# Three projection banks, and the scan one step further behind, in a fused Mamba2 block

**Trace summary.** The page is one execution under the profiler, slowest core; times in us unless marked ns, Lnnn a source line. Parts: engine busy times, 40 slices in busy tenths (PEclk is TensorE's granted clock), DMA queues, the critical chain, the costliest instruction groups (busy, mean ns, idle before and its releaser), DMA issues.

```text
span 411.6 us, 8323 instructions; the slowest of 8 cores (405.7 to 411.6 us)
## 1 busy us (share of the span) xinstructions
PE 356.0 (86%) x2849; PEld 262.6 (64%) x2849; DVE 317.9 (77%) x751; ACT 220.8 (54%) x491; POOL 133.1 (32%) x129
## 2 busy tenths in 40 slices
PE   8898887887997997996996987998789889999993
PEld 4795566776786675874774775666563435776760
DVE  2671788898997897989998898898897398585443
ACT  4861648759667567676657458348440056152110
POOL 0430365444563453453542454245211000100000
PEclk9989999899998998999997899799699899999997
DMA  7998938487499996698696489195139100000000
GB/s 207 318 294 227 256 76 292 168 257 228 122 274 294 264 268 255 158 322 233 166 281 231 125 264 300 36 290 191 53 108 312 42 2 1 2 0 2 1 0 13
DMA packets 26824, 71.30 MB, mean 173 GB/s; under 512 B 3888, under 2 KB 4020, under 8 KB 26140
## 3 DMA queue, kind: packets, MB, share of 16 engines
q1 hardware_dynamic: 26784, 70.79, 57.5%
HBM read 70.61 MB, written 0.16 MB: 172 GB/s over the span
## 4 chain that ended last, share of the span: by engine, by line
DVE 27%; issue 26%; PE 25%; ACT 5%; POOL 0%; DVEq 0%; POOLq 0%; ACTq 0%
DVE v L118 9%; PE bank L885 5%; DVE m_m_own L1184 4%; PE bank L102 4%; PE bank L104 3%; PE bank L103 3%; DVE m_nib_dn L1238 3%; ACT L1058 2%; PE bank L862 2%; DVE m_x_dt L1170 2%; PE bank L931 2%; DVE zs_gu L1241 2%; PE bank L957 1%; ACT csb L1060 1%; DVE raw_w L1327 1%
## 5 line engine op out<-in xcount | busy, mean ns | idle before, releaser
L1423 POOL TENSOR_TENSOR w_lo<-raw_w,w_hi 128x512 fp32r<-128x512 f32 x61 | 82.8, 1357 | 125.6 <-ACT w_hi L1032 125.6
L102 PE MATMUL bank<-x_hi,w_hi 128*128 128x260 f32 x256 | 81.6, 319 | 24.2 <-DVE v L118 22.4
L118 DVE SCALAR_TENSOR_TENSOR v<-bank,first,v 128x256 f32<-128x256 f32 x192 | 91.5, 477 | 2.8
L102 PEld LDWEIGHTS bank<-x_hi,w_hi 128*128 128x128 f32 x256 | 50.5, 197 | 41.4 <-issue 33.8
L104 PE MATMUL bank<-x_hi,w_lo 128*128 128x260 f32 x256 | 74.8, 292 | 0.0
L103 PE MATMUL bank<-x_lo,w_hi 128*128 128x260 f32 x256 | 74.6, 291 | 0.0
L1037 ACT ACTIVATE v<-bank,first 128x256 f32<-128x256 f32 x62 | 34.9, 562 | 48.7 <-PE bank L104 48.2
L103 PEld LDWEIGHTS bank<-x_lo,w_hi 128*128 128x128 f32 x256 | 50.8, 198 | 0.2
L104 PEld LDWEIGHTS bank<-x_hi,w_lo 128*128 128x128 f32 x256 | 50.6, 198 | 0.0
L1054 ACT ACTIVATE m_xs<-v 128x256 f32<-128x256 f32 x64 | 26.5, 414 | 33.9 <-DVE v L118 33.9
L1032 ACT ACTIVATE w_hi<-raw_w 128x512 fp32r<-128x512 f32 x61 | 37.6, 616 | 0.4 <-PEq L164 0.4
(11 more groups left out here) (232 smaller groups left out, 744.5 us busy)
## 6 DMA issues: line engine op xcount, KB each, us to landing
raw_w<-in_w_main SPq DMA_DIRECT2D x64, 512.0 KB, 6.4
m_raw_o<-in_w_out SPq DMA_DIRECT2D x54, 256.0 KB, 6.0
raw_w<-in_w_pair SPq DMA_DIRECT2D x8, 512.0 KB, 9.8
csb<-cs_rows SPq DMA_DIRECT2D x16, 256.0 KB, 6.5
m_w_dn<-in_q_dn SPq DMA_DIRECT2D x10, 256.0 KB, 6.1
raw_w<-in_w_out SPq DMA_DIRECT2D x5, 512.0 KB, 8.8
q_gu<-in_q_gu SPq DMA_DIRECT2D x4, 344.0 KB, 9.4
p_wk<-in_wk_t SPq DMA_DIRECT2D x1, 1024.0 KB, 15.3
```

The source lines that it names most:

```text
L102: nc.tensor.matmul(out, w_hi, x_hi, start=first, stop=False)
L118: return nc.vector.scalar_tensor_tensor(out=v[:, 0:n], in0=pre[:, PAD - lag:PAD - lag + n], scalar=conv_w[:, col, TAPS - 1 - lag:TAPS - la ...
L1423: nc.gpsimd.tensor_tensor(w_lo[:, n % HALVES, :], raw_w[:, slot(n), HID:], w_hi[:, n % HALVES, :].bitcast(F32), ALU.subtract).then_inc(S[" ...
```

**Old kernel.**

| | before |
|---|---|
| median of 3 runs | 414.85 us |
| profiled execution, its time | 413.4 us |
| its span on the slowest core (core 4) | 411.6 us |
| span of the eight cores | 405.7 to 411.6 us |
| TensorE busy | 356.0 us (86%) |
| VectorE busy | 317.9 us (77%) |
| ScalarE busy | 220.8 us (54%) |
| GpSimd busy | 133.1 us (32%) |
| x projections, first to last start | 56.7 to 303.4 us |

**Reference program.**

```python
proj = hidden_states @ in_proj_w.T
gate, xBC, dt = jnp.split(proj, [INTER, INTER + CONV_DIM], axis=-1)
conv = jax.lax.conv_general_dilated(xBC_t, conv_w, ...)          # 4 taps, one filter for each channel
xBC = jax.nn.silu(jnp.swapaxes(conv + conv_b[None, :, None], 1, 2))
x, Bm, Cm = jnp.split(xBC, [INTER, INTER + NG * SS], axis=-1)
...
Lmat = jnp.where(tri, jnp.exp(seg), 0.0)
xdt = xc * dtc[..., None]
scores = jnp.einsum('bclhn,bcshn->bchls', Cc, Bc) * Lmat
Ydiag = jnp.einsum('bchls,bcshp->bclhp', scores, xdt)
...
Y = (Ydiag + Yoff).reshape(Bsz, S, H, P) + x * D[None, None, :, None]
...
yg = y * jax.nn.silu(gate)
rstd = jax.lax.rsqrt(jnp.mean(jnp.square(yg_g), axis=-1, keepdims=True) + EPS)
out = (yg_g * rstd).reshape(Bsz, S, INTER) * norm_w
return out @ out_proj_w.T
```

**Patch.** The x projections go round three banks and no longer two, and the gate has one bank in place of two. The ring of silu outputs has four tiles, not three. Transposes, dt weighting, scans, scores and all that follows move one step back. The scan's outputs of even and odd quads lie in the two halves of one bank. The skip addition writes to `yg`, and the gating works there in place; `y1` is gone. ScalarE makes every eighth first tap at the head of its step, and VectorE has another order within a step.

```diff
-W_RING, O_RING, HALVES, CS_RING = 5, 6, 3, 4
+W_RING, O_RING, HALVES, CS_RING, X_BANKS, XS_RING = 5, 6, 3, 4, 3, 4
...
-    x_bank, g_bank, bank_tr, bank_y, bank_acc, bank_r = banks[0:2], banks[2:4], banks[4], banks[5], banks[6], banks[7]
+    x_bank, g_bank = (banks[0], banks[1], banks[3]), banks[2]
+    bank_tr, bank_y, bank_acc, bank_r = banks[4:8]
...
             def project_x(n):
-                reach(pe, S["tap"], 3 * (n - 1))
+                reach(pe, S["tap"], 3 * (n - X_BANKS + 1))
...
             def project_gate(n):
                 if pair == 0:
-                    reach(pe, S["gate"], q - 1)
+                    reach(pe, S["g_tok"], q)
...
             def transpose_gate(q):
                 pe.wait_ge(S["g_tok"], q + 1)
+                reach(pe, S["gate"], q)
...
             def scan(n):
                 if t == 0:
-                    reach(pe, S["y1"], q)
-                o = t * OWN
+                    reach(pe, S["y1"], q - 1)
+                o = (q % 2 * QUAD + t) * OWN
...
@@ TensorE's steps
-                if at(p, 3) is not None:
-                    transpose_x(p - 3)
-                if at(p, 5) is not None:
-                    scan(p - 5)
+                if at(p, 4) is not None:
+                    transpose_x(p - 4)
+                if at(p, 6) is not None:
+                    scan(p - 6)
...
             def silu_x(n):
-                reach(act, S["tr"], n - 2)
-                reach(act, S["xd"], n - 2)
+                reach(act, S["tr"], n - XS_RING + 1)
+                reach(act, S["xd"], n - XS_RING + 1)
...
@@ ScalarE's steps
             for p in range(STEPS):
+                if at(p, 3, PER_GROUP) is not None:
+                    first_tap(p)
                 if at(p, -AHEAD) is not None and p > 0:
                     halve(p + AHEAD)
...
-                if at(p, 0) is not None and p >= AHEAD:
+                if at(p, 0) is not None and p >= AHEAD and p % PER_GROUP != 3:
                     first_tap(p)
...
             def add_skip(q):
-                reach(dve, S["yg"], q)
-                nc.vector.tensor_tensor(y1[:], bank_y[:, 0:QUAD * OWN].rearrange("p (a t) -> p a t", a=QUAD),
+                reach(dve, S["yr"], q // 2 - 1)
+                nc.vector.tensor_tensor(yg[:, q // 2 % 2, (q % 2) * QUAD:(q % 2) * QUAD + QUAD, :],
+                                        bank_y[:, q % 2 * QUAD * OWN:(q % 2 + 1) * QUAD * OWN].rearrange("p (a t) -> p a t", a=QUAD),
                                         xd[:, q % 2], ALU.add).then_inc(S["y1"], 1)
...
@@ VectorE's steps
-                if at(p, 9, QUAD) is not None:
-                    add_skip(at(p, 9, QUAD))
-                if at(p, 4) is not None:
-                    weigh(p - 4)
+                if at(p, 10, QUAD) is not None:
+                    add_skip(at(p, 10, QUAD))
                 if at(p, 1) is not None and p - 1 >= TAPPED:
                     tap(p - 1, 1)
-                if at(p, 9, QUAD) is not None:
-                    gate_y(at(p, 9, QUAD))
+                if at(p, 5) is not None:
+                    weigh(p - 5)
                 if at(p, 1) is not None and p - 1 >= TAPPED:
                     tap(p - 1, 2)
+                if at(p, 10, QUAD) is not None:
+                    gate_y(at(p, 10, QUAD))
+                if at(p, 20, PER_GROUP) is not None:
+                    normalize(at(p, 20, PER_GROUP))
+                if at(p, 1) is not None and p - 1 >= TAPPED:
+                    tap(p - 1, 3)
+                if at(p, 19, PER_GROUP) is not None:
+                    diagonal(at(p, 19, PER_GROUP))
+                if at(p, 20, PER_GROUP) is not None:
+                    weigh_channels(at(p, 20, PER_GROUP))
+                if at(p, 18, PER_GROUP) is not None:
+                    mean(at(p, 18, PER_GROUP))
                 for n in range(2):
                     if at(p, n, PER_GROUP) is not None:
                         exponents(2 * at(p, n, PER_GROUP) + n)
-                    if at(p, 3 + 3 * n, PER_GROUP) is not None:
-                        scores_off(2 * at(p, 3 + 3 * n, PER_GROUP) + n)
-                        scores_own(2 * at(p, 3 + 3 * n, PER_GROUP) + n)
-                if at(p, 19, PER_GROUP) is not None:
-                    normalize(at(p, 19, PER_GROUP))
-                if at(p, 18, PER_GROUP) is not None:
-                    diagonal(at(p, 18, PER_GROUP))
-                if at(p, 1) is not None and p - 1 >= TAPPED:
-                    tap(p - 1, 3)
-                if at(p, 19, PER_GROUP) is not None:
-                    weigh_channels(at(p, 19, PER_GROUP))
-                if at(p, 17, PER_GROUP) is not None:
-                    mean(at(p, 17, PER_GROUP))
+                    if at(p, 4 + 3 * n, PER_GROUP) is not None:
+                        scores_off(2 * at(p, 4 + 3 * n, PER_GROUP) + n)
+                        scores_own(2 * at(p, 4 + 3 * n, PER_GROUP) + n)
```

More of the change, by code:

```diff
@@ L635, in main @@
     v = K["v"]
-    xs = sb("xs", [P, 3, SEQ])
+    xs = sb("xs", [P, XS_RING, SEQ])
     x_dt = sb("x_dt", [P, 3, 2, P])
@@ L641, in main @@
     gate = sb("gate", [P, 2, QUAD, OWN])
-    y1, yg = sb("y1", [P, QUAD, OWN]), sb("yg", [P, 2, PER_GROUP, OWN])
+    yg = sb("yg", [P, 2, PER_GROUP, OWN])
     sq = sb("sq", [P, 2, QUAD * OWN])
@@ L819, in project_x @@
                 pe.wait_ge(S["w_lo"], n + 1)
-                reach(pe, S["tap"], 3 * (n - 1))
+                reach(pe, S["tap"], 3 * (n - X_BANKS + 1))
                 for kt in range(KT):
                     ks = slice(kt * P, kt * P + P)
-                    ins = split_product(nc, x_bank[n % 2][:, 0:COLS], w_hi[:, n % HALVES, ks], w_lo[:, n % HALVES, ks],
+                    ins = split_product(nc, x_bank[n % X_BANKS][:, 0:COLS], w_hi[:, n % HALVES, ks], w_lo[:, n % HALVES, ks],
                                         K["x_hi"][:, kt, :], K["x_lo"][:, kt, :], kt == 0, kt == KT - 1)
@@ L831, in project_gate @@
                 if pair == 0:
-                    reach(pe, S["gate"], q - 1)
-                gate_pair(nc, g_bank[q % 2][:, pair * P:pair * P + P], [raw_w[:, slot(m), 0:HID] for m in (n, n + 1)],
+                    reach(pe, S["g_tok"], q)
+                gate_pair(nc, g_bank[:, pair * P:pair * P + P], [raw_w[:, slot(m), 0:HID] for m in (n, n + 1)],
                           K["x_own"]).then_inc(S["g_mm"], 1)
@@ L838, in transpose_gate @@
                 pe.wait_ge(S["g_tok"], q + 1)
+                reach(pe, S["gate"], q)
                 for pair in range(2):
-                    ins = nc.tensor.transpose(g_bank[q % 2][:, (2 + pair) * P:(3 + pair) * P], g_tok[:, pair * P:pair * P + P],
+                    ins = nc.tensor.transpose(g_bank[:, (2 + pair) * P:(3 + pair) * P], g_tok[:, pair * P:pair * P + P],
                                               K["ident"][:])
@@ L846, in transpose_x @@
                 reach(pe, S["x_dt"], n)
-                nc.tensor.transpose(bank_tr[:, 0:P], xs[:, n % 3, P:], K["ident"][:])
-                nc.tensor.transpose(bank_tr[:, P:2 * P], xs[:, n % 3, 0:P], K["ident"][:])\
+                nc.tensor.transpose(bank_tr[:, 0:P], xs[:, n % XS_RING, P:], K["ident"][:])
+                nc.tensor.transpose(bank_tr[:, P:2 * P], xs[:, n % XS_RING, 0:P], K["ident"][:])\
                     .then_inc(S["tr"], 1)
@@ L917, in _ @@
                     transpose_gate(at(p, 4 - EARLY_GATE, QUAD))
-                if at(p, 16, PER_GROUP) is not None:
-                    sum_squares(at(p, 16, PER_GROUP))
-                if at(p, 18, PER_GROUP) is not None:
-                    spread_rstd(at(p, 18, PER_GROUP))
+                if at(p, 17, PER_GROUP) is not None:
+                    sum_squares(at(p, 17, PER_GROUP))
+                if at(p, 19, PER_GROUP) is not None:
+                    spread_rstd(at(p, 19, PER_GROUP))
                 if p >= TILES:
@@ L1036, in first_tap @@
                 reach(act, S["silu"], n - 2)
-                nc.scalar.activation(v[:, n % 3, :], x_bank[n % 2][:, PAD:COLS], ACT.Identity,
+                nc.scalar.activation(v[:, n % 3, :], x_bank[n % X_BANKS][:, PAD:COLS], ACT.Identity,
                                      bias=K["conv_b"][:, n:n + 1], scale=K["conv_w"][:, n, TAPS - 1:TAPS])\
@@ L1046, in skip @@
                     reach(act, S["y1"], q - 1)
-                nc.scalar.activation(xd[:, q % 2, t, :], xs[:, n % 3, OFF:], ACT.Copy, scale=K["d_col"][:, n:n + 1])\
+                nc.scalar.activation(xd[:, q % 2, t, :], xs[:, n % XS_RING, OFF:], ACT.Copy, scale=K["d_col"][:, n:n + 1])\
                     .then_inc(S["xd"], 1)
@@ L1051, in silu_x @@
                 act.wait_ge(S["tap"], 3 * n + 3)
-                reach(act, S["tr"], n - 2)
-                reach(act, S["xd"], n - 2)
-                nc.scalar.activation(xs[:, n % 3, :], v[:, n % 3, :], ACT.Silu).then_inc(S["silu"], 1)
+                reach(act, S["tr"], n - XS_RING + 1)
+                reach(act, S["xd"], n - XS_RING + 1)
```

(22 more changed lines are left out.)

**After the run.** Change in run time: -4.7%.

The changed kernel took 395.77 us (median of 4 runs, 393.25 to 396.23) beside 415.26 us before (median of 4): 19.5 us less. One of the four executions of the kernel before took 1780.26 us; the other three took 413.92 to 415.67, with a median of 414.85, beside which the gain is 19.1 us. The ratio is 0.9529 with a 95% interval of 0.9484 to 0.9574, so 4.7% faster; this ratio, and those of the experiments, is formed without that execution and without runs in which the chip was in a slower state, and so can differ a little from the ratio of two medians.

A forecast was written before the change was run, and what follows sets the result against it. The prediction took VectorE to set the pace in the loop, with waits to recover. Its terms, 12.6 + 6 - 4 - 3, were put at about 11 us of gain, giving 404 us, with a range of 396 to 413.

The forecast's parts named there:

- VectorE sets the pace: While the 64 x tiles pass, VectorE bounds the loop, busy 36.13 and 36.66 of 40 us in two stretches.
- the forecast that the gain lies in VectorE's idle time: In the loop, no arithmetic is removed; added slack returns part of VectorE's waiting, for a net gain of about 11 us.
- four waits of VectorE: In the loop: 12.6 us for exponentials, 2.8 at taps, 7.0 for transposes, 2.6 for the scan; 25.0 us together.
- Scores one step later: Off-chunk scores a step later find their exponentials ready, so VectorE's whole wait of 12.6 us goes.
- The third bank and the slack: Transposes and scans one step behind, with a third projection bank, return about half of the other 12.4 us: 6 us.
- The dt weighting behind the first tap: It frees the transposes' single bank later, so part of TensorE's wait stays and comes back to VectorE: costs 4 us.
- A pipe one step longer: The longer pipe and the last group's normalization coming one step later cost 3 us.
- Its slower rival: New order lengthens 24 VectorE instructions a loop by half a microsecond, waits only moving: about 424 us; slower by over 2%: 0.05.
- VectorE's idling of 22 us: VectorE idles about 9% of a loop of some 245 us, about 22 us, almost all in four recorded waits.

**Why the prediction was right in direction and too small.**

**The measured cause.** Before, VectorE set the pace of the loop, and its exponents (the arguments of the decays) and scores (the decays times the chunk products) stood at a bad place: ahead of the third tap, in a step in which the exponentials were not ready and GpSimd's subtraction for `w_lo`, the low part of a coming tile's weights, was under way. There they cost a wait of 12.6 us and ran at means of 1164 to 1229 ns in place of about 690. That the subtraction makes them long, and that the kernel pays for it, is shown: with the subtraction cut to 16 of its 512 columns in the kernel before, and VectorE's order left alone, they ran at 680 to 702 ns and the kernel took 383.2 us, 31.9 us less, while the wait stayed at 13.8 us. A shorter subtraction also reaches the projection sooner; TensorE had no wait for it in the trace before, but no run separates that. What the wait for the exponentials costs by itself no run shows either.

The change moved exponents and scores behind the third tap, and the scores one step later too. Each move alone, in the kernel before, shortened both the wait and the instructions, and made the kernel faster than the whole change did: one step later 24.9 us (390.0 us), behind the third tap 27.4 us (387.6 us); the whole change gave 19.5 us (395.8 us). With one of them in place the other adds nothing: with exponents and scores put back ahead of the third tap the changed kernel took 396.6 us, and VectorE's new order alone, without the later step and the banks, gave 394.8 us.

**VectorE sets the pace.** This step held for the kernel before: with the subtraction cut to 16 columns VectorE's busy time fell by 39.8 us and the kernel's by 31.9 us. After the change it no longer holds. With exponents and scores back ahead of the third tap VectorE was busy for 16.7 us more, and the kernel took 0.9 us more.

**The step that failed: the forecast that the gain lies in VectorE's idle time.** The prediction added up four waits of VectorE, for exponentials, transposes, scans and first taps, to 25.0 us, took VectorE's busy time as fixed because no arithmetic is removed, and counted how much of the waits would go. The four waits did not shrink in sum: they went from 12.6, 7.0, 2.6 and 2.8 us to 0, 1.4, 8.5 and 22.4 (with the idling ahead of the taps), 32.3 in all, and VectorE's idle time rose by 14.8 us. Its busy time fell by 34.9 us with the same 751 instructions, a term that the prediction put at nothing. It named long-running VectorE instructions only as a danger, as its way to a slower kernel. The trace before already held the other reading: 1164 ns for an off-chunk score of 128x512 beside 680 ns for the product with the norm weights, of the same shape.

**Scores one step later: 12.6 us forecast, 24.9 measured alone.** The wait did go to 0. The rest came with it: 17.7 us less busy time and 5.5 us less waiting for transposes, against 8.6 us more idling ahead of the taps.

**The third bank and the slack: 6 us forecast together.** Taking the third bank back moved the time from 395.77 to 396.04 us, within the intervals. The transposes' and scans' added slack was not run by itself; the new VectorE order reached 394.8 us without any of it.

**The dt weighting behind the first tap: a cost of 4 us forecast.** Alone in the kernel before this move cost 4.1 us (ratio 1.0100, 1.0072 to 1.0128); beside the scores' place behind the third tap it cost about 7 us (387.6 to 394.8). That the first figure meets the forecast is in part luck, since the way was another: TensorE's wait for the dt weighting grew by just 0.9 us, and the larger new wait was VectorE's for first taps, 10.4 us.

**A pipe one step longer: 3 us forecast.** The part behind the last projection grew from 108.2 to 112.1 us, 3.9 us. In the kernels with the old lags of the normalization it did not grow: 108.1 us with exponents and scores behind the third tap, 107.4 with the scores one step later.

**The size.** The forecast was a gain of 11 us, the range ended at 396, and 19.5 us and 395.77 came out; that the time lies only just outside the range says little for the sum, since the gain came on another way. The measured parts do not add up either: the gain of the scores one step later less the two costs (24.9 - 4.1 - 3.9) is 16.9 us. In the traces the loop is as long with the whole change as with the scores alone one step later (median of eight cores 222.4 us in both), and it is the way from the last projection to the end that differs (112.1 beside 107.4 us).

Three sums of the prediction are off, none by enough to matter. Its terms make 11.6 us and not about 11. Its slower rival, 24 instructions of half a microsecond more, comes to 427 us from 414.85 and not to 424. And VectorE's idling of 22 us, smaller than the four waits said to be most of it, was taken from the two fullest stretches; over the six from 60 to 300 us it is 25.5 of 240 us.

**What bounds the kernel now is open.** TensorE is busy for 38.10 of 40 us in one stretch, the DMA engines have a share of up to 0.98, and on the profiled core ScalarE waits 14.4 us for weight loads where 0.4 us of idling stood before. Those loads cannot be all of it: on cores 0 and 6 of the same execution this wait does not show, and their loops took 222.0 and 222.6 us beside 223.5. No run separates the rest.

**What to carry to other kernels.**

Compare the mean time of an instruction with the same shape elsewhere in the trace: where one runs at nearly double, look up in the timeline what its neighbour engine does at that moment, since the busy time of the pace-setting engine is a thing that an order can change. In an in-order engine, try work that nobody needs soon behind the instruction that starts the next round, and not between it and its inputs; here that was worth 27.4 us. And when a change holds two moves that can do the same job, undoing one proves nothing; do each alone in the kernel before.

**What the runs showed of the hardware.**

Exponents and scores, whose operands all lie in SBUF, ended only after GpSimd's subtraction when they started behind it. A score that started 0.04 us behind it took 1.78 us and ended 0.55 us after it, while one without it took 0.68 us. Taps, with one operand in PSUM, stayed at means of 475 to 480 ns in every trace. The Trainium skill, in "SBUF — State Buffer", section "Who interferes with whom", says that a VectorE instruction with two SBUF inputs contends with a GpSimd instruction that reads SBUF, and that the order of issue decides which of the two is blocked. The traces agree with it, 0.68 against 1.78 us. The diagonal, which reads one tile and one number for each partition, ran long too: 1.16 us when it started 0.17 us behind a subtraction, 0.25 without one.

It also went the other way. Cut to 16 columns, the subtraction took 0.22 us beside taps, and 0.51 us when an exponents instruction had started 0.25 us ahead of it:

```profile
162.81 0.22 POOL L1424 TENSOR_TENSOR w_lo<-raw_w,w_hi 128x16 fp32r<-128x16 f32 x1 [1.88 <-ACT w_hi L1033]
...
164.62 0.68 DVE L1180 TENSOR_TENSOR m_m_own<-csb,k_tok 128x512 f32<-128x512 f32 x1
164.87 0.51 POOL L1424 TENSOR_TENSOR w_lo<-raw_w,w_hi 128x16 fp32r<-128x16 f32 x1 [0.62 <-ACT w_hi L1033]
```

TensorE's mean granted clock on the eight cores, as a share of full speed, was 0.943 to 0.951 before, 0.958 to 0.970 after, and 0.974 to 0.984 with the scores alone behind the third tap. It does not simply follow TensorE's waits for VectorE: for taps and dt weighting together these were 33.2, 14.7 and 17.6 us in the three traces. How much of the gain is the clock's was not separated.
